# A decoder on one core: order of the work in its Perceiver stage, and when its context rows are loaded

### What does this kernel compute?

```python
x = x + _L1_xattn_ref(ctx_768, _layernorm(x, axis=-1), mask_BxS2_bk0, ...)
x = x + _L1_ffn_ref(x, ...)
...
def _L1_xattn_ref(x, latents, mask, ...):            # x: 16 x 128 x 192, latents: 16 x 128 x 256
    xn = layernorm(x, ln_x_g, ln_x_b)
    ln = layernorm(latents, ln_l_g, ln_l_b)
    q = ln @ Wq.T
    kv = jnp.concatenate([xn @ Wkv.T, ln @ Wlkv.T], axis=1)
    k, v = (kv[..., :INNER], kv[..., INNER:])        # 4 heads of 64
    qn = rmsnorm(q, qn_g) * SCALE
    kn = rmsnorm(k, kn_g)
    attn = jnp.einsum('bhid,bhjd->bhij', qn, kn)
    attn = softmax(where(mask, attn, lowest))
    return einsum('bhij,bhjd->bhid', attn, v) @ Wo.T + bo

def _L1_ffn_ref(x, ...):
    z = layernorm(x) * ln_g + ln_b
    z_bn = (mean(z, axis=1) - bn_mean) * rsqrt(bn_var + EPS) * bn_g + bn_b
    probs = softmax(z_bn @ Wr + br)
    idx = argmax(probs)
    h = relu(z @ W_down[idx] + b_down[idx])
    return (h @ W_up[idx] + b_up[idx]) * probs[idx]
```

### Which lines change?

The context rows are issued one batch earlier (in the last step of the loop that is a batch 16, so the array gets one more batch of zeros). In VectorE's program norm, queries and keys (lag 2) and the maximum of the scores (lag 3) come ahead of the statistics, the sum of squares (lag 1) ahead of the routing, and xn, cn and z behind the routing. GpSimd takes the root of the norms ahead of the expert's number. On TensorE the projections of queries and context come ahead of the sentence's transposes and routing product, and ScalarE squares p_c ahead of the first half of z. No operation is added or removed.

```diff
--- before.py
+++ after.py
@@ -1342,8 +1342,8 @@
             sp.dma_start(mask_u8[:], k.mask.rearrange("(a n) s -> a (n s)", a=1)).then_inc(mask_loaded, 16)
 
             def work(st):
-                if st.has(0) and (not isinstance(st.pair, int) or st.pair > 0):
-                    n, s = st.n(0), st.slot(0)
+                if not isinstance(st.pair, int) or 1 <= st.step < N:
+                    n, s = st.n(-1), st.slot(-1)
                     sp.wait_ge(xn_ready, n - 1)
                     sp.dma_start(token[:, s, :], k.ctx_tok[bass.ds(n, 1)].rearrange("a s c -> (a s) c")).then_inc(
                         token_loaded[s], 16)
@@ -1402,6 +1402,11 @@
                     else:
                         nc.gpsimd.tensor_tensor(rstd[:, at], rstd[:, at], k.const("power")[:, 0:at.stop - at.start],
                                                 ALU.pow).then_inc(rstd_ready, 1)
+                if st.has(1):
+                    n = st.n(1)
+
+                    pool.wait_ge(ss_ready, n + 1)
+                    nc.gpsimd.tensor_tensor(norm[:], norm[:], k.const("root"), ALU.pow).then_inc(norm_steps, 1)
                 if st.has(7):
                     n = st.n(7)
 
@@ -1409,11 +1414,6 @@
                     hold(pool, choice_ready, n + 1)
                     nc.gpsimd.tensor_scalar(expert_i[:, st.slot(7):st.slot(7) + 1], choice_of[:], -1.0, float(E), ALU.mult,
                                             ALU.add).then_inc(expert_ready, 1)
-                if st.has(1):
-                    n = st.n(1)
-
-                    pool.wait_ge(ss_ready, n + 1)
-                    nc.gpsimd.tensor_tensor(norm[:], norm[:], k.const("root"), ALU.pow).then_inc(norm_steps, 1)
 
             pipeline(pool, N, 7, work)
 
@@ -1479,13 +1479,12 @@
                     after(act, ss_ready, n)
                     square_of(0, p_q)
                     square_of(1, p_l)
+                    act.wait_ge(proj_ready, 3 * n + 3)
+                    square_of(2, p_c)
                 if st.has(6):
                     act.wait_ge(zt_ready, st.n(6) + 1)
                     act.nop(nofuse=True)
                     z_turned(0)
-                if st.has(1):
-                    act.wait_ge(proj_ready, 3 * st.n(1) + 3)
-                    square_of(2, p_c)
                 if st.has(8):
                     n, s = st.n(8), st.slot(8)
                     if st.starts(8):
@@ -1536,6 +1535,29 @@
                     link.then(nc.vector.tensor_tensor(bn_shift[:], bn_gain[:], col("bnm"), ALU.mult))
                     link.then(nc.vector.tensor_tensor(bn_shift[:], col("bnb"), bn_shift[:], ALU.subtract))
                     link.then(nc.vector.tensor_scalar(bn_gain[:], bn_gain[:], 1.0 / S, None, ALU.mult))
+                if st.has(2):
+                    n = st.n(2)
+                    dve.wait_ge(norm_steps, n + 1)
+                    nc.vector.tensor_scalar(norm[:], norm[:], XD ** -0.5, 1e-8, ALU.mult, ALU.max).then_inc(
+                        rnorm_ready, 1)
+                    dve.wait_ge(rnorm_ready, 2 * n + 1)
+                    nc.vector.reciprocal(norm[:], norm[:]).then_inc(rnorm_ready, 1)
+                    dve.wait_ge(rnorm_ready, 2 * n + 2)
+                    dve.wait_ge(v_copied, n + 1)
+                    after(dve, qkt_ready, n)
+                    for i, src in enumerate((p_q, p_l, p_c)):
+                        t = nc.vector.tensor_tensor(
+                            qk[:, i * XH:(i + 1) * XH, :], src[:, 0:D].rearrange("p (h c) -> p h c", c=XD),
+                            norm[:, i * XH:(i + 1) * XH].unsqueeze(2).to_broadcast([P, XH, XD]), ALU.mult)
+                    t.then_inc(qk_ready, 1)
+                if st.has(3):
+                    n = st.n(3)
+                    dve.wait_ge(s_ready, n + 1)
+                    after(dve, exp_ready, 2 * n)
+                    nc.vector.tensor_reduce(smax[:], p_s[:].rearrange("p i (a b) -> p i a b", b=2 * P), AX.X,
+                                            ALU.max).then_inc(max_ready, 1)
+                    dve.wait_ge(max_ready, n + 1)
+                    nc.vector.tensor_scalar(smax[:], smax[:], -XD ** -0.5, None, ALU.mult).then_inc(less_ready, 1)
                 if st.has(5):
                     hold(dve, x_ready, st.n(5) + 1)
                     t = nc.vector.bn_stats(stats[:, 1, :], row(k.x, st.n(5)))
@@ -1555,42 +1577,6 @@
                         if there:
                             t = nc.vector.bn_aggr(mv[:, i, :], stats[:, i, :])
                     t.then_inc(mv_ready, 1)
-                if st.has(2):
-                    n = st.n(2)
-                    dve.wait_ge(norm_steps, n + 1)
-                    nc.vector.tensor_scalar(norm[:], norm[:], XD ** -0.5, 1e-8, ALU.mult, ALU.max).then_inc(
-                        rnorm_ready, 1)
-                    dve.wait_ge(rnorm_ready, 2 * n + 1)
-                    nc.vector.reciprocal(norm[:], norm[:]).then_inc(rnorm_ready, 1)
-                    dve.wait_ge(rnorm_ready, 2 * n + 2)
-                    dve.wait_ge(v_copied, n + 1)
-                    after(dve, qkt_ready, n)
-                    for i, src in enumerate((p_q, p_l, p_c)):
-                        t = nc.vector.tensor_tensor(
-                            qk[:, i * XH:(i + 1) * XH, :], src[:, 0:D].rearrange("p (h c) -> p h c", c=XD),
-                            norm[:, i * XH:(i + 1) * XH].unsqueeze(2).to_broadcast([P, XH, XD]), ALU.mult)
-                    t.then_inc(qk_ready, 1)
-                if st.has(3):
-                    n = st.n(3)
-                    dve.wait_ge(s_ready, n + 1)
-                    after(dve, exp_ready, 2 * n)
-                    nc.vector.tensor_reduce(smax[:], p_s[:].rearrange("p i (a b) -> p i a b", b=2 * P), AX.X,
-                                            ALU.max).then_inc(max_ready, 1)
-                    dve.wait_ge(max_ready, n + 1)
-                    nc.vector.tensor_scalar(smax[:], smax[:], -XD ** -0.5, None, ALU.mult).then_inc(less_ready, 1)
-                if st.has(0) or st.has(5):
-                    dve.wait_ge(rstd_ready, st.step + 1)
-                if st.has(0):
-                    n, s = st.n(0), st.slot(0)
-                    after(dve, in_ready, n)
-                    nc.vector.tensor_scalar(xn[:], row(k.x, n), mv[:, 0, 0:1], rstd[:, 0:1], ALU.subtract, ALU.mult)
-                    nc.vector.tensor_scalar(cn[:], token[:, s, :], mv[:, 2, 0:1], rstd[:, 2:3], ALU.subtract,
-                                            ALU.mult).then_inc(xn_ready, 1)
-                if st.has(5):
-                    n, s = st.n(5), st.slot(5)
-                    after(dve, zt_ready, n - 1)
-                    nc.vector.tensor_scalar(z[:, s, :], row(k.x, n), mv[:, 1, 0:1], rstd[:, 1:2], ALU.subtract,
-                                            ALU.mult).then_inc(z_ready, 1)
                 if st.has(8):
                     n, s = st.n(8), st.slot(8)
                     dve.wait_ge(total_ready, n + 1)
@@ -1604,6 +1590,10 @@
                 if st.has(3):
                     normalised(0)
                     normalised(1)
+                if st.has(1):
+                    n = st.n(1)
+                    dve.wait_ge(sq_ready, 3 * n + 3)
+                    nc.vector.tensor_reduce(norm[:], square[:], AX.X, ALU.add).then_inc(ss_ready, 1)
                 if st.has(7):
                     n = st.n(7)
                     dve.wait_ge(logits_ready, n + 1)
@@ -1618,10 +1608,19 @@
                     dve.wait_ge(score_ready, n + 1)
                     after(dve, expert_ready, n)
                     nc.vector.tensor_reduce(choice_of[:], score[:], AX.X, ALU.max).then_inc(choice_ready, 1)
-                if st.has(1):
-                    n = st.n(1)
-                    dve.wait_ge(sq_ready, 3 * n + 3)
-                    nc.vector.tensor_reduce(norm[:], square[:], AX.X, ALU.add).then_inc(ss_ready, 1)
+                if st.has(0) or st.has(5):
+                    dve.wait_ge(rstd_ready, st.step + 1)
+                if st.has(0):
+                    n, s = st.n(0), st.slot(0)
+                    after(dve, in_ready, n)
+                    nc.vector.tensor_scalar(xn[:], row(k.x, n), mv[:, 0, 0:1], rstd[:, 0:1], ALU.subtract, ALU.mult)
+                    nc.vector.tensor_scalar(cn[:], token[:, s, :], mv[:, 2, 0:1], rstd[:, 2:3], ALU.subtract,
+                                            ALU.mult).then_inc(xn_ready, 1)
+                if st.has(5):
+                    n, s = st.n(5), st.slot(5)
+                    after(dve, zt_ready, n - 1)
+                    nc.vector.tensor_scalar(z[:, s, :], row(k.x, n), mv[:, 1, 0:1], rstd[:, 1:2], ALU.subtract,
+                                            ALU.mult).then_inc(z_ready, 1)
                 if st.has(4):
                     n = st.n(4)
                     dve.wait_ge(o_ready, n + 1)
@@ -1700,6 +1699,14 @@
                     pe.wait_ge(in_copied, 2 * n + 1)
                     after(pe, qk_ready, n)
```

(55 more changed lines are left out.)

### What did one profiled run look like?

The page is one execution under the profiler, slowest core; times in us unless marked ns, Lnnn a source line. Parts: engine busy times, 40 slices in busy tenths (PEclk is TensorE's granted clock), DMA queues, the critical chain, the costliest instruction groups (busy, mean ns, idle before and its releaser), DMA issues. The chain is left out here.

```text
span 1068.2 us, 22862 instructions
## 1 busy us (share of the span) xinstructions
PE 882.3 (83%) x7703; PEld 656.9 (62%) x7704; DVE 558.2 (52%) x1421; ACT 393.4 (37%) x1108; POOL 246.0 (23%) x406
## 2 busy tenths in 40 slices
PE   4888847999998708999995799999955998778875
PEld 1444415777776708999995577777733565445553
DVE  2999963555553613343341545545424675655652
ACT  1444422444443401212120234334323676555651
POOL 1666631000000450000001211111013242232221
PEclk9999966999999558999998899999987999898986
DMA  4893012000000021111122200000000000000000
GB/s 166 281 400 137 20 31 83 13 9 11 7 7 2 2 79 40 35 34 34 34 74 68 92 12 11 15 10 5 1 15 8 8 5 18 10 18 9 14 16 25
DMA packets 37728, 49.68 MB, mean 47 GB/s; under 512 B 4836, under 2 KB 32260, under 8 KB 37544
## 3 DMA queue, kind: packets, MB, share of 16 engines
q1 hardware_dynamic: 34168, 39.98, 11.0%
q0 software_dynamic: 2640, 7.21, 2.0%
q10 hardware_dynamic: 864, 1.76, 0.5%
HBM read 36.59 MB, written 12.34 MB: 46 GB/s over the span
## 5 line engine op out<-in xcount | busy, mean ns | idle before, releaser
L763 DVE TENSOR_REDUCE a_smax<-a_p_s 128x4 f32<-128x512 f32 x128 | 81.9, 682 | 53.6 <-PE a_p_s L874 53.6
L771 DVE TENSOR_SCALAR a_q_t<-a_p_q,constants,a_q_bias 128x128 f32<-128x128 f32 x128 | 43.7, 403 | 100.9 <-PE a_p_q L828 100.9
L701 ACT ACTIVATE a_prob<-a_p_s 128x512 f32<-128x512 f32 x128 | 66.1, 602 | 68.8 <-PE a_p_s L937 68.8
L1266 PEld LDWEIGHTS e_p_h<-e_xs_t,e_w_now 128*128 128x128 f32 x736 | 88.3, 197 | 2.0 <-issue 0.9
L1266 PE MATMUL e_p_h<-e_xs_t,e_w_now 128*128 128x128 f32 x736 | 88.5, 280 | 0.5 <-ACT e_xs_t L1183 0.5
L1252 PE MATMUL e_p_y<-w,e_hidden_t 128*128 x368 | 83.2, 379 | 0.0
L1252 PEld LDWEIGHTS e_p_y<-w,e_hidden_t 128*128 128x128 f32 x368 | 68.1, 190 | 8.6
L170 POOL TENSOR_SCALAR a_rstd<-a_mv 128x1 f32<-128x1 f32 x32 | 6.1, 191 | 273.4 <-DVE a_mv L786 273.4
L1188 ACT ACTIVATE e_hidden_t<-e_p_h,e_b_now 128x128 f32<-128x128 f32 x92 | 26.3, 368 | 112.3 <-PE e_p_h L1266 112.3
L1204 DVE TENSOR_SCALAR e_hidden_t<-e_p_h,e_b_now 128x128 f32<-128x128 f32 x92 | 25.9, 343 | 74.3 <-PE e_p_h L1266 74.3
L525 PE MATMUL l_p_q<-l_wq,l_xn_t 128*128 128x512 f32 x128 | 61.9, 607 | 0.0
(11 more groups left out here) (260 smaller groups left out, 2021.9 us busy)
## 6 DMA issues: line engine op xcount, KB each, us to landing
w<-in_w_w SPq DMA_DIRECT2D x16, 1024.0 KB, 12.3
tokens_by_expert<-l_zero SPq DMA_DIRECT2D x23, 128.0 KB, 3.9
e_xs<-tokens_by_expert SPq DMA_DIRECT2D x23, 128.0 KB, 2.0
experts_output<-e_y POOLq DMA_DIRECT2D x23, 128.0 KB, 2.0
x<-in_x_seq SPq DMA_DIRECT2D x4, 512.0 KB, 5.6
x_by_sequence<-x SPq DMA_DIRECT2D x16, 128.0 KB, 1.7
x<-x_by_sequence SPq DMA_DIRECT2D x4, 512.0 KB, 6.2
out<-p_result SPq DMA_DIRECT2D x16, 128.0 KB, 1.7
```

The source lines that it names most:

```text
L701: nc.scalar.activation(prob[:, i, :], p_s[i][:], ACT.Exp).then_inc(exp_ready, 1)
L763: nc.vector.tensor_reduce(smax[:, i, 0:4], halves(p_s[i][:]), AX.X, ALU.max).then_inc(max_ready, 1)
L771: t = nc.vector.tensor_scalar(q_t[:, half, parity], p_q[:, half * P:(half + 1) * P], k.const("parity")[:, parity:parity + 1], q_bias[:, ha ...
L1266: t = nc.tensor.matmul(o, w1_now[:, s, i, j * P:(j + 1) * P], xs_t[:, i, :], start=i == 0, stop=i == KD - 1)
```

### What were the times without the change?

| | |
|---|---|
| median of 3 runs | 1075.27 us (1067.93 to 1079.34) |
| the profiled execution | 1069.83 us, span 1068.2 us, mean granted clock 0.912 |
| busy, share of the span | PE 83%, DVE 52%, ACT 37%, POOL 23% |
| PE busy in 860 to 880 us of the span | 19.23 of 20 us, granted clock 1.00 |
| PE busy in 960 to 980 us of the span | 15.25 of 20 us, granted clock 0.90 |
| VectorE busy in 960 to 980 us | 12.38 of 20 us |

### What was predicted before the run?

The Perceiver's full step was taken as bound by a loop through VectorE and TensorE, not by busy time; 29 us from full steps plus 2 to 3 us elsewhere made 31 us off 1075: 1044 us, between 1031 and 1058.

### What happened to the run time?

Change in run time: -3.4%.

The kernel changed takes 1036.26 us (median of 4 runs, 1031.85 to 1039.96), the kernel before beside it 1072.47 us (1067.93 to 1079.34; a fourth run of 1069.68 us lowers the median of three, 1075.27): a ratio of 0.9655, 95% interval 0.9582 to 0.9729, 3.5% faster. The profiled execution took 1033.5 us, its span is 1031.8 us (before 1068.2), the mean granted clock 0.920 (before 0.912). Busy shares are hardly moved: PE 85%, DVE 54%, ACT 38%, POOL 24%.

A forecast was written before the change was run, and what follows sets the result against it.

The forecast's parts named there:

- The sum: Perceiver stage: 29 us in eight full steps plus 2 to 3 us in some eight more; 31 us off 1075.
- The eight full steps, 29 us: Perceiver, query products at 879.26 to 1006.04 us: eight steps fall to 12.24 us each, 126.8 to 97.9 us.
- What a late load costs: Perceiver full steps: one late load costs VectorE's wait (2.11 us) and, through TensorE's lower clock, some 1.5 us more.
- what the order is worth by itself: Norm and queries ahead of VectorE's statistics: a few tenths in each of some eight steps more, 2 to 3 us.
- Outside the full steps, 2 to 3 us: Some eight further Perceiver steps: TensorE's transposes of the next inputs then hide the statistics, 2 to 3 us.
- The context projection earlier: Gives GpSimd's 2.3 us power time to end before the next step begins; keeps the gain and adds none.
- The other side, 1089 us: xn, cn, z before the residual sum: +29 us over 24 steps, only 15 us off; slower by over 1%: 0.02.

### Why was the prediction right, and where a step of it missed?

The main cause, with its number: in VectorE's program the queries and keys of each step stood behind the statistics of context rows whose load was still on its way, and TensorE waited for them. With that one block moved ahead and nothing else changed, the kernel took 1039.46 us against 1070.63 us before (ratio 0.9709, 95% 0.9682 to 0.9736), 31 of the 36 us that the whole change takes off, and its eight full steps 98.66 us in place of 126.78 us. With only the load issued a batch earlier it took 1048.27 us and 102.63 us.

**The sum.** The prediction added 29 us in the eight full steps and 2 to 3 us in some eight other steps. Measured, by the traces: 29.0 us and 7.4 us. The first term held; the second was less than half of what came, and part of that came in a place that was not looked at.

**The eight full steps, 29 us.** The prediction took the first step after the last load (12.24 us) as the pace that the full steps would reach, 97.9 us for eight. They take 97.82 us. The reason that it held: the batch that is being loaded gives TensorE no work, so that step held all of a full step's matmuls, with TensorE busy in 12.11 of its 12.24 us. It showed the bound by TensorE's work alone, and the full steps now run at that bound (busy 96.85 of 97.82 us).

**What a late load costs.** It was said to be VectorE's wait (15.0 us for the seven loads) and, through the clock, 1.5 us more for each: 25.5 us in all. The earlier load alone took 24.2 us off the full steps, 15.7 us of TensorE's idle time and 8.5 us of busy time. So the account holds in total, but the clock's part did not come with each load. These are the windows of two neighbouring full steps of the kernel before, in the same columns as above:

```profile
894.64:909.52 14.88, 11.96 (x74) 7.88 (x74) 9.12 (x29) 8.78 (x29) 4.47 (x8) 1.00 0.05 15
909.52:926.51 16.99, 13.64 (x74) 8.71 (x74) 9.32 (x29) 8.85 (x29) 4.48 (x8) 0.90 0.05 15
```

Five of the eight full steps had a granted clock of 0.90 and cost 1.7 us more busy time; the three others had 1.00. After two of the seven waits, of 3.42 and 3.03 us, the projection for the latents' keys and values (p_l) still ran at the full clock (1.88 us).

**The step that missed: what the order is worth by itself.** The prediction gave the 29 us to the earlier loads together with the order, and to norm and queries ahead of the statistics by themselves "a few tenths" a step, 2 to 3 us. That term was mis-sized. With everything but the earlier load the kernel took 1034.08 us and 97.82 us in the full steps, the same as with it: the order brings the 29.0 us without the load. The two are two ways past one wait. The load alone leaves 7.4 us of TensorE's waits for the queries, behind statistics that are ready but still come first. The order alone leaves the load as late as it was, and nothing notices, because its rows are wanted only 3.2 us after the query product. A further delay of 2 us shows the same: 19.5 us in the full steps of the old order, 1.8 us in those of the new one. The Trainium skill, "DMA: Bandwidth & Descriptors", section "Rules for kernel authors", advises to issue a transfer early, compute, and wait on its semaphore late; here the late wait alone was enough, and the early issue on top of it added nothing that can be measured. The block that was moved has five operations and not four (two on the norm, three products), in the 1.5 us that were given.

**Outside the full steps, 2 to 3 us.** Measured 7.4 us: 3.6 us ahead of them and 3.8 us behind. The part ahead is the order's too: from the first context statistics to the query product of the first full step the kernel before took 90.8 us, that with the earlier load alone 92.4 us, that with all but the earlier load 86.4 us. The part behind was not foreseen. From the query product of batch 14 to the end the kernel with the earlier load alone took 62.5 us (1048.0 - 985.55), as before (62.2), that with norm and queries first alone 60.4 us, that with VectorE's whole new order and the load 58.9 us, the kernel changed 58.3 us. These are single executions, and the kernel with all but the earlier load took 59.2 us there with the code of the kernel changed, so a difference of 1 us is not read. Which of the other moved blocks gives the last 1.5 us was not tried.

**The context projection earlier, "keeps the gain and adds none".** The time bears out that it keeps it: with the programs of GpSimd, ScalarE and TensorE put back the kernel took 1041.66 us, 5.4 us more than changed, and 6.3 us more in the full steps. The reason given, the root on GpSimd that must end before the next step, is not what the full steps show; TensorE waited for VectorE's reads of the router's logits (4.9 us in ten waits), which stood behind a late sum of squares.

**The other side, 1089 us.** It put the layer norms' results (xn, cn and z) on the loop through VectorE and TensorE that sets the pace. They are not on it: in a full step of the kernel changed VectorE has them done and still waits 1.0 us for TensorE before the residual sum, as this row of its timeline shows:

```profile
935.16 0.42 DVE L1629 TENSOR_TENSOR x<-p_p_k,x 128x256 f32 x1 [1.04 <-PE p_p_k L1772]
```

### What carries over to other kernels?

In an engine's fixed program, look at what stands behind each wait for a transfer: work that is ready, and for which another engine is waiting, should go ahead of it. An earlier load and a later wait for it are two cures for one wait. Here their gains did not add (24.2 and 29.0 us alone, 29.0 us together in the full steps), so price each alone. The order was the stronger one here; it also took a further 2 us of delay for 1.8 us in eight steps. To forecast the pace that such a cure can reach, find a step of the same trace that lacks the wait but has all the work of the engine that will bind next.

### What did the runs show of the hardware?

TensorE's clock did not follow the length of a single wait. In the kernel before a wait of 3.42 us for the queries left the projection p_l behind it at 1.88 us, and one of 3.18 us was followed by a p_l of 3.50 us:

```profile
895.78 0.33 PE L1693 MATMUL p_p_q<-constants,p_qk 128*128 128x128 f32 x1 [3.42 <-DVE p_qk L1569]
896.49 1.88 PE L1654 MATMUL p_p_l<-p_wl,p_in_t 128*128 128x512 f32 x4
...
927.65 0.33 PE L1693 MATMUL p_p_q<-constants,p_qk 128*128 128x128 f32 x1 [3.18 <-DVE p_qk L1569]
928.43 3.50 PE L1654 MATMUL p_p_l<-p_wl,p_in_t 128*128 128x512 f32 x4
```

With waits of at most 1.2 us in the full steps (the earlier load alone) their clock was 1.00 throughout; with waits of 4.8 to 5.4 us (the load 2 us later in the old order) the full steps behind the first had clocks of 0.79 to 0.91 and p_l took 2.57 to 3.62 us. A stretch at less than 1.00 is one that ran in part at the lower of the two levels, 1.2 GHz, and else at 2.4 GHz. The Trainium skill, "TensorE: Matmul & The Clock Gate", section "HAM oscillation — how this bites in real kernels", tells of a kernel in which each wait for a transfer drops the clock again; the rows of the load 2 us later agree, those of the kernel before only after five of seven waits.
